# Two mixture-of-experts stages: gate weights applied with tokens on partitions instead of spread over feature rows

## The diff under test

- `spread_gates`, `turn_gates`, `cwt_*`, the spread copies and both `gather` steps go from the two stages, and so does the memset of `cwt`.
- ScalarE copies each pair's output out of PSUM with its bias (`keep_outputs`, `ACT.Identity`); TensorE turns it by 8 transposes of 128x128 (`turn_outputs`) into the fourth PSUM area; VectorE multiplies it there by the token-major gates, broadcast over the 64 features (`weigh`); GpSimd adds the two experts of a pair to `mem.h` in two additions (for the last pair VectorE does them, in halves).
- All pairs use one PSUM area `Y`. The units start after the fourth hidden chunk instead of the eighth, the ring of hidden chunks has 6 places instead of 10, and the last two units are cut into halves by columns.
- Elsewhere only fill counts change: 20 to 19 (moe1), 11 to 10 (moe2), 12 to 11 (moe3), 7 to 8 (attn2), 10 to 9 (attn3).

```diff
 # on_pool
-        nc.gpsimd.memset(cwt[:].bitcast(F32), 0.0).then_inc(S["cwt_zeroed"], 1)
+        for p in range(LAST):
+            pool.wait_ge(S["weighed"], p + 1)
+            for part in range(2):
+                if 2 * p + part:
+                    pool.wait_ge(S["added"], 2 * p + part)
+                nc.gpsimd.tensor_tensor(h_by_parity, h_by_parity, tokens_of(p, part), ALU.add).then_inc(S["added"], 1)
 # on_vector
-        cwt_vector(nc, dve, S, cwt, T)
-        for p in range(PAIRS - 1):
-            dve.wait_ge(S["experts"], p + 1)
-            dve.wait_ge(S["spread_ready"], p + 1)
-            nc.vector.scalar_tensor_tensor(wy[:, p], Y[p][:], b2[:, p:p + 1], cwb[:, p], ALU.add, ALU.mult
-                                           ).then_inc(S["weighed"], 1)
...
+        def weigh(p, tiles):
+            nc.vector.tensor_tensor(prod[:, p % 2, tiles], YT.rearrange("p (j e c) -> p j e c", e=2, c=C)[:, tiles],
+                                    gate.cw[:, tiles, 2 * p:2 * p + 2].unsqueeze(3).to_broadcast(
+                                        [128, tiles.stop - tiles.start, 2, C]), ALU.mult).then_inc(S["weighed"], 1)
+
+        for p in range(LAST):
+            dve.wait_ge(S["y_turned"], p + 1)
+            if p >= 2:
+                dve.wait_ge(S["added"], 2 * p - 2)
+            weigh(p, slice(0, TT))
+        dve.wait_ge(S["added"], 2 * LAST)
+        for r in range(2):
+            dve.wait_ge(S["y_turned"], LAST + 1 + r)
+            weigh(LAST, slice(4 * r, 4 * r + 4))
+            half = h_by_parity[:, r]
+            dve.wait_ge(S["weighed"], LAST + 1 + r)
+            nc.vector.tensor_tensor(half, half, tokens_of(LAST, 0)[:, r], ALU.add).then_inc(S["summed"], 1)
+            dve.wait_ge(S["summed"], r + 1)
+            nc.vector.tensor_tensor(half, half, tokens_of(LAST, 1)[:, r], ALU.add).then_inc(S["kept"], 1)
 # on_scalar
-        def spread(p):
-            act.wait_ge(S["spread_psum"], p + 1)
-            nc.scalar.activation(cwb[:, p], CB[:], ACT.Copy).then_inc(S["spread_ready"], 1)
...
+        def keep_outputs(p, at):
+            act.wait_ge(S["experts"], p + 1 + (at.start > 0))
+            nc.scalar.activation(ys[:, p % 2, at], Y[:, at], ACT.Identity, bias=b2[:, p:p + 1]).then_inc(S["ys_ready"], 1)
+
+        for n in range(3):
             evict(n)
         gate_scalar(nc, act, S, gate)
...
+        evict(3)
+        for u in range(1, UNITS):
+            for n in (2 * u + 2, 2 * u + 3):
+                if n < CHUNKS:
+                    evict(n)
+            if u % 2 and u < UNITS - 1:
+                p = u // 2
+                if p >= 2:
+                    act.wait_ge(S["y_turned"], p - 1)
+                keep_outputs(p, slice(0, L))
+        act.wait_ge(S["y_turned"], LAST - 1)
+        for r in range(2):
+            keep_outputs(LAST, cols(r))
 # on_tensor
+        def half_unit(u, r):
...
+        def unit(u):
+            if u == 0:
+                pe.wait_ge(S["gate"], 1)
+            elif u % 2 == 0:
+                pe.wait_ge(S["ys_ready"], u // 2)
+            pe.wait_ge(S["hid_ready"], 2 * u + 2)
+            half_unit(u, 0)
+            half_unit(u, 1).then_inc(S["experts" if u % 2 else "half_experts"], 1)
+
+        def turn_outputs(p, r):
             for k in range(TT // 2):
+                at = 512 * r + 128 * k
+                last = nc.tensor.transpose(YT[:, at:at + 128], ys[:, p % 2, at:at + 128], mem.ident[:])
             return last
...
         hidden(0)
         score_pairs(nc, pe, S, xt, w("wr"), SC)
-        for n in range(1, AHEAD):
+        for n in range(1, 4):
             hidden(n)
-        turn_gates(nc, pe, S, gate, mem, T)
-        for n in range(AHEAD, CHUNKS):
-            if n < AHEAD + PAIRS:
-                spread(n - AHEAD)
-            hidden(n)
-            if n == CHUNKS - 1:
-                pe.wait_ge(S["summed"], 2)
-                pe.wait_ge(S["hid_ready"], CHUNKS - 1)
-                for r in range(2):
-                    gather(0, r)
-            unit(n - AHEAD)
-        for r in range(2):
-            pe.wait_ge(S["weighed"], PAIRS + r)
-            gather(PAIRS - 1, r).then_inc(S["out_psum"], 1)
+        unit(0)
+        for u in range(1, UNITS - 2):
+            hidden(2 * u + 2)
+            hidden(2 * u + 3)
+            unit(u)
+            if u % 2 == 0:
+                turn(u // 2 - 1)
+        first, second = UNITS - 2, UNITS - 1
+        hidden(CHUNKS - 2)
+        hidden(CHUNKS - 1)
+        pe.wait_ge(S["ys_ready"], LAST)
+        turn(LAST - 1)
+        pe.wait_ge(S["hid_ready"], CHUNKS)
+        half_unit(first, 0)
+        half_unit(second, 0).then_inc(S["experts"], 1)
+        half_unit(first, 1)
+        pe.wait_ge(S["ys_ready"], LAST + 1)
+        pe.wait_ge(S["weighed"], LAST)
+        turn_outputs(LAST, 0).then_inc(S["y_turned"], 1)
+        half_unit(second, 1).then_inc(S["experts"], 1)
+        pe.wait_ge(S["ys_ready"], LAST + 2)
+        turn_outputs(LAST, 1).then_inc(S["y_turned"], 1)
```

More of the change, by code:

```diff
@@ L394, in __init__, with gate_vector @@
         self.parts = sb("cw_parts", [128, TT, 2, E], FR) if top2 else None
-def gate_vector(nc, dve, mem, S, gate, scores, bias):
+def gate_vector(nc, dve, mem, S, gate, scores, bias, whole=False):
     lg, m8, i8, dif, ex, wtop, hot, cw = gate.lg, gate.m8, gate.i8, gate.dif, gate.ex, gate.wtop, gate.hot, gate.cw
@@ L437, in gate_vector @@
         own()
-        step(nc.vector.tensor_tensor(cw[:], hot[:, 0], hot[:, 1], ALU.add))
+        ins = nc.vector.tensor_tensor(cw[:], hot[:, 0], hot[:, 1], ALU.add)
+        if whole:
+            ins.then_inc(S["weights_ready"], 1)
+            return
+        step(ins)
         own()
@@ L608, in stage_moe_wide @@
 def stage_moe_wide(nc, mem, ctx, stage, before):
-    PAIRS, CHUNKS, UNITS, AHEAD, RING = E // 2, 2 * E, E, 8, 10
+    PAIRS, CHUNKS, UNITS, RING = E // 2, 2 * E, E, 6
+    LAST = PAIRS - 1
     relu = stage == "moe1"
@@ L619, in stage_moe_wide, with cols, tokens_of @@
     hid = sb("hid", [128, RING, L])
-    cwt = sb("cwt", [128, L], FR)
-    cwb = sb("cwb", [128, PAIRS, L])
-    wy = sb("wy", [128, PAIRS, L])
+    ys = sb("ys", [128, 2, L])
+    prod = sb("prod", [128, 2, TT, 2, C])
     gate = Gate(sb, True)
     S = open_sems(nc, mem, stage, LN_SEMS + XT_SEMS + GATE_SEMS + (
-        "hidden", "hid_ready", "cwt_zeroed", "cwt_psum", "cwt_ready", "spread_psum", "spread_ready", "half_experts", "experts", "weighed",
-        "summed", "out_psum", "kept"))
+        "hidden", "hid_ready", "half_experts", "experts", "ys_ready", "y_turned", "weighed", "added", "summed", "kept"))
     HB, SC, T = mem.pairs[0:2], mem.bank[4:6], mem.bank[6:8]
-    CB = mem.pairs[3]
-    Y = (mem.pairs[2], mem.pairs[2], mem.pairs[3], mem.pairs[2])
-    OUT = mem.bank[0:2]
+    Y, YT = mem.pairs[2], mem.pairs[3]
     def chunk_of(n):
         return 4 * (n // 4) + 2 * (n % 2) + n // 2 % 2
-    def on_pool(pool):
-        nc.gpsimd.memset(cwt[:].bitcast(F32), 0.0).then_inc(S["cwt_zeroed"], 1)
+    def cols(r):
+        return slice(512 * r, 512 * r + 512)
+    def tokens_of(p, part):
+        return prod[:, p % 2, :, part].rearrange("p (r k) c -> p r k c", r=2)
+    h_by_parity = mem.h[:, 0].rearrange("p (k r) c -> p r k c", r=2)
+    def on_pool(pool):
+        for p in range(LAST):
[4 more added lines that the diff above has]
+                nc.gpsimd.tensor_tensor(h_by_parity, h_by_parity, tokens_of(p, part), ALU.add).then_inc(S["added"], 1)
     def on_vector(dve):
@@ L642, in on_vector @@
         pairs_vector(nc, dve, S, T, xt)
-        gate_vector(nc, dve, mem, S, gate, mem.pairs[2].rearrange("p (r x) -> p r x", r=2)[:, :, 0:TT // 2 * E], w("br"))
-        cwt_vector(nc, dve, S, cwt, T)
-        for p in range(PAIRS - 1):
-            dve.wait_ge(S["experts"], p + 1)
-            dve.wait_ge(S["spread_ready"], p + 1)
-            nc.vector.scalar_tensor_tensor(wy[:, p], Y[p][:], b2[:, p:p + 1], cwb[:, p], ALU.add, ALU.mult
-                                           ).then_inc(S["weighed"], 1)
[L650 to L654, removed]
@@ L655, in on_vector @@
-        p = PAIRS - 1
-        dve.wait_ge(S["spread_ready"], p + 1)
-        for r in range(2):
[L658 to L661, removed]
-        for r in range(2):
[L663 to L666, removed]
+        gate_vector(nc, dve, mem, S, gate, mem.pairs[2].rearrange("p (r x) -> p r x", r=2)[:, :, 0:TT // 2 * E], w("br"),
+                    whole=True)
@@ new lines, in on_vector @@
+        dve.wait_ge(S["weights_ready"], 1)
+        def weigh(p, tiles):
[7 more added lines that the diff above has]
+            weigh(p, slice(0, TT))
@@ L681, in evict @@
                                  bias=b1[:, chunk:chunk + 1]).then_inc(S["hid_ready"], 1)
-        def spread(p):
-            act.wait_ge(S["spread_psum"], p + 1)
-            nc.scalar.activation(cwb[:, p], CB[:], ACT.Copy).then_inc(S["spread_ready"], 1)
-        for n in range(2):
+        def keep_outputs(p, at):
```

(54 more changed lines are left out.)

## What the kernel has to compute

```python
# L1 (L2 the same with gelu, and a softmax over the two best logits)
gate_scores = jnp.einsum('bsd,ed->bse', x, Wg) + bg
topk_scores, topk_idx = jax.lax.top_k(gate_scores, 2)
topk_probs = jax.nn.softmax(topk_scores, axis=-1)
combine = jnp.sum(topk_probs[..., None] * one_hot(topk_idx, E), axis=-2)
out = zeros_like(x)
for e in range(8):
    h = relu(jnp.einsum('bsd,hd->bsh', x, W1[e]) + b1[e])    # 64 -> 256
    y = jnp.einsum('bsh,dh->bsd', h, W2[e]) + b2[e]          # 256 -> 64
    out = out + combine[..., e:e+1] * y
h = h + moe(layernorm(h))                                    # the residual outside
```

## Where the time went without the edit

| | before |
|---|---|
| time, median of 3 (lowest to highest) | 352.56 us (352.45 to 353.44) |
| the profiled execution: time / span of its slowest core | 351.85 us / 350.1 us |
| spans of the 8 cores | 343.5 to 350.1 us |
| PE busy over the span | 311.9 us (89%) |
| DVE (VectorE) busy | 181.2 us (52%) |
| ACT (ScalarE) busy | 153.1 us (44%) |
| POOL (GpSimd) busy | 39.5 us (11%) |

### One profiled run, no edit

One profiled execution on the slowest core, in us unless ns is written; L12 is line 12 of the kernel. 1 busy time (PEld: TensorE's weight loads), 2 busy tenths in 40 slices (PEclk: granted clock), 3 DMA queues, 4 the chain that ended last, 5 costly groups with the idle time before them and its releaser, 6 DMA issues. The chain is left out here.

```text
span 350.1 us, 4932 instructions; the slowest of 8 cores (343.5 to 350.1 us)
## 1 busy us (share of the span) xinstructions
PE 311.9 (89%) x1814; PEld 200.7 (57%) x1814; DVE 181.2 (52%) x603; ACT 153.1 (44%) x295; POOL 39.5 (11%) x58
## 2 busy tenths in 40 slices
PE   3899989999689998999886999889998998999991
PEld 3667988874267673322553678333257687787440
DVE  0088898165555574025344665401435998661454
ACT  1057576535162237753243565666325320445230
POOL 9103245210030000000000000000002000000040
PEclk9999999999989999999989999999998999998797
DMA  7996000000000000000000000000000000000001
GB/s 152 308 322 246 3 1 2 2 0 0 3 1 2 0 1 2 1 0 0 2 0 0 2 0 3 0 2 0 0 0 3 1 2 0 0 2 0 0 0 31
DMA packets 4874, 9.56 MB, mean 27 GB/s; under 512 B 1009, under 2 KB 3825, under 8 KB 4594
## 3 DMA queue, kind: packets, MB, share of 16 engines
q1 hardware_dynamic: 3490, 8.13, 7.4%
q10 hardware_dynamic: 1360, 1.11, 1.5%
HBM read 8.98 MB, written 0.26 MB: 26 GB/s over the span
## 5 line engine op out<-in xcount | busy, mean ns | idle before, releaser
L182 PE MATMUL banks<-zeros 128*128 128x256 f32 x372 | 94.0, 407 | 6.0 <-PEq L195 5.1
L182 PEld LDWEIGHTS banks<-zeros 128*128 128x128 f32 x372 | 73.0, 202 | 21.5 <-issue 8.3
L478 PE MATMUL banks<-moe_xt,img_moe 64*128 64x512 f32 x152 | 41.3, 635 | 3.4 <-ACT moe_hid L680 1.8
L680 ACT ACTIVATE moe_hid<-banks,img_moe 128x1024 f32<-128x1024 f32 x32 | 35.0, 1111 | 20.3 <-PE banks L478 19.7
L723 PE MATMUL banks<-moe_hid,img_moe 128*64 128x512 f32 x128 | 31.0, 605 | 0.0
L175 ACT ACT_TABLE_LOAD x17 | 21.8, 1283 | 15.2 <-PEq L195 15.0
L478 PEld LDWEIGHTS banks<-moe_xt,img_moe 64*128 64x128 f32 x152 | 11.8, 185 | 23.9 <-ACT moe_hid L680 16.7
L648 DVE SCALAR_TENSOR_TENSOR moe_wy<-banks,img_moe,moe_cwb 128x1024 f32<-128x1024 f32 x6 | 7.7, 1284 | 33.1 <-PE banks L723 33.1
L161 ACT ACTIVATE ve<-mv,eps 128x4 f32<-128x4 f32 x20 | 5.9, 297 | 39.1 <-DVE mv L140 39.1
L723 PEld LDWEIGHTS banks<-moe_hid,img_moe 128*64 128x64 f32 x128 | 7.8, 136 | 19.9 <-issue 18.2
L893 PE MATMUL banks<-img_moe,moe_hid 128*128 128x512 f32 x32 | 16.6, 672 | 0.0
(11 more groups left out here) (292 smaller groups left out, 501.8 us busy)
## 6 DMA issues: line engine op xcount, KB each, us to landing
img_moe<-image_moe SPq DMA_DIRECT2D x2, 1582.0 KB, 19.9
img_moe<-image_moe SPq DMA_DIRECT2D x1, 937.0 KB, 21.0
img_moe<-image_moe SPq DMA_DIRECT2D x1, 710.0 KB, 12.8
raw<-x ACTq DMA_DIRECT2D x2, 256.0 KB, 8.9
raw<-x SPq DMA_DIRECT2D x2, 256.0 KB, 9.6
img_attn<-image_attn SPq DMA_DIRECT2D x1, 451.0 KB, 19.5
img_attn<-image_attn SPq DMA_DIRECT2D x1, 434.0 KB, 12.2
img_attn<-image_attn SPq DMA_DIRECT2D x1, 385.0 KB, 13.4
```

The source lines that it names most:

```text
L182: nc.tensor.matmul(bank[:, 0:256], mem.zeros[:, 0:128], mem.zeros[:], start=True, stop=True)
L478: last = nc.tensor.matmul(banks[:, 512 * r:512 * r + 512], w1[rows_of(r), 128 * chunk:128 * chunk + 128], xt[rows_of(r), 0:512], start=Tru ...
L680: nc.scalar.activation(hid[:, n % RING], HB[n % 2][:], ACT.Relu if relu else ACT.Gelu, bias=b1[:, chunk:chunk + 1]).then_inc(S["hid_ready" ...
```

## A guess before measuring

The prediction took TensorE to pace both wide MoE stages: 8.5 us of removed blocks less 4.4, 1.2 and 0.2 is 2.7 us a stage, 5.4 for both, so 347.2 us, with a range of 344.6 to 350.8.

## Measured

The edit saved 1.6% of the run time.

The kernel takes 348.40 us after the change (median of 10 runs) against 353.81 us before (10 runs); the ratio is 0.9841, 95% interval [0.9802, 0.9881], that is 4.2 to 7.0 us less, 5.6 in the middle.

The account below looks back on a forecast made before the run.

Parts of the forecast that it names:

- TensorE sets the pace: Both wide MoE stages: TensorE has hardly a gap, so stage time is the sum of its blocks and a tail.
- The earlier start of the units only changes the order: Both wide MoE stages: starting units earlier was given no gain; the 16 hidden chunks and 8 units stay.
- 26 us of copies: ScalarE in a wide MoE stage: some 26 us of copies in a stage of 39.
- Removed blocks, 8.5 us a stage less 4.4 for the turns: TensorE, each stage: 1.88 us wait, four spreads (2.7), two gathers of 2.0 go; four turns of 1.1 us come.
- The longer tail, 1.2 us: Stage end: about 3 us after the last half unit against 2.6 before; waits give back about 1.2 us.
- 0.2 for GpSimd: Stage end: GpSimd's last two additions, 1.26 us each, cost 0 to 0.5 us; 0.2 in the sum.
- Sum: 2.7 us a stage predicted: Each wide MoE stage: 8.5 less 4.4, less 1.2, less 0.2 is 2.7 us saved, 5.4 for both.
- The longer idle tail lowers TensorE's clock: Next stage: the longer idle tail lowers TensorE's clock, part of the slower case losing 4 us a stage.
- the rival: Slower kernel: output-area hold-ups and a lowered clock lose 4 us a stage, giving 355 us; slower by over 0.3%: 0.08.
- a hold-up of 1 us at the single output area: Copying a pair's outputs delays the next pair's first unit and next hidden chunks by 1 us each time.
- The fill counts move nothing: Altered fill counts: they move nothing by themselves.

## Afterwards

### Why the prediction was right, and where its steps missed

**Main cause.** The kernel got faster by 5.6 us because each of the two wide MoE stages, which TensorE paces, takes 38.94 us instead of 42.46, together 7.04 us less; a part of that is given back behind them. With the order of the work put back alone (units from the eighth hidden chunk, chunk and unit in turn) a stage took 40.80 us: so 1.66 us of the 3.52 come from applying the gates with tokens on partitions, with the new end of the stage, and 1.86 us from the new order.

**TensorE sets the pace: right.** The stages shrank by what its blocks and its waits for ScalarE shrank. By the distance of starts, in us (core 1, rounded to 0.1):

| block | before | after |
|---|---|---|
| hidden chunks with the gate scores and their waits | 18.4 | 16.7 |
| units | 15.0 | 14.9 |
| gates' transposes, spreads, first gather | 6.5 | none |
| turns, with a wait of 0.4 | none | 4.1 |
| the end behind the last unit | 2.6 | 3.2 |

That TensorE "has hardly a gap" was not so in the first eight chunks before: there it waited for ScalarE's copies, 0.2 to 0.4 us at a time.

**"The earlier start of the units only changes the order": wrong, and the step that failed.** It was priced at nothing, and the new order (units from the fourth chunk, and two chunks at a time) is worth 1.86 us a stage. The first eight chunks before ran at the pace of ScalarE, which has to empty one of two PSUM areas before the next chunk may start: two chunks cost 2.35 us there, and 1.92 between units after. After, only four chunks run at that pace, and units fill TensorE's time while ScalarE empties. Single chunks between units cost 2 x 1.06 us, two in a row 1.92, and these cover ScalarE's 1.11 us copy of the outputs. With two chunks and two units at a time, but the first unit still behind the eighth chunk, the stage took 40.07 us: 0.73 us is the pairing, 1.13 the early start. The 26 us of copies that the prediction gave ScalarE were 21.8 in this stage; that sum over the stage hid that ScalarE set the pace at its start.

**Removed blocks, 8.5 us a stage less 4.4 for the turns: right.** The removed ones measured 8.4 in the trace, and a turn of eight transposes 1.02 to 1.10 us where 1.1 was estimated.

**The longer tail, 1.2 us, and 0.2 for GpSimd: too small.** The prediction's own figures give more than 1.2: about 3 us less half a turn (0.55) is 2.45, against the 0.6 left of 2.6 without the gather, so 1.85. Measured were 2.0: from the last half unit's end to the last addition 3.24 us less half a turn (0.58) is 2.66, against 2.60 less a gather (1.92), 0.68. And TensorE waits 0.39 us for the last hidden chunk's copy ahead of the split units, which the sum did not have. GpSimd's additions took 1.27 us each and cost about nothing. The gate path so brought 1.66 us a stage where the sum had 2.7. The Trainium skill, in "GPSIMD Engine Reference", section "Elementwise — side-by-side cycle accounting", puts a two-input operation at about 2.6 cycles an element at 1.2 GHz, by which these 512 elements would take an estimated 1.11 us before dispatch; the trace agrees, with 1.27 us for the whole instruction.

**Sum: 2.7 us a stage predicted, 3.52 measured.** That 5.4 us were forecast and 5.6 measured for the kernel is luck: the order brought 1.86 us a stage that the sum had at nothing, the gate path brought 1.0 less than it had, and behind the stages a loss met the larger gain. In the mean of the eight cores of the two profiled executions the two attention stages took 1.4 and 0.7 us more and moe3 1.1, against the 7.04 gained. The first two are the clock, as the run with a filled tail shows; moe3 ran at a lower clock too (0.88 in core 1, where it took 28.85 us, against 1.00 in the core that took 25.7), but what lowered it there stays open.

**"The longer idle tail lowers TensorE's clock": this part of the rival came true.** The prediction named it in its case for a slower kernel and had nothing for it in the sum. The other half of that case, a hold-up of 1 us at the single output area, did not come: the copy lies under a pair of chunks. After the change TensorE is idle for 0.79 us, does 0.66 us of transposes and is idle for 2.74 us up to the next stage (1.58 before). In core 1 the clock fell in that idle time; the next stage's start had 0.62 in the mean, its fill (16 matmuls on zeros) took 6.32 us, and that start 8.36 us instead of 6.25. With matmuls on zeros added in the tail alone the same fill took 3.69 us and the start 6.28 us at a clock of 1.00, the two attention stages together 3.2 us less than in the kernel after, and the median core 338.7 us instead of 342.8. The Trainium skill, in "TensorE: Matmul & The Clock Gate", section "What's actually happening", says that the chip sets this clock by how busy the engine has recently been, at 1.2 or 2.4 GHz; the run with the filled tail agrees, since with the idle time filled the stretch ran at 1.00.

**"The fill counts move nothing": nearly.** The one shorter fill ahead of moe2 gives 0.4 us (39.89 us to 39.49 in the rest of that stretch), as there the fill itself holds up the transposes. The longer one in attn2 costs about as much where the clock is low. With the five old counts put back, a core at the full clock took 0.39 us more from moe1 to moe2, and one at the low clock 0.03 us more.

### What to carry to other kernels

When one engine paces a stage and another empties its PSUM areas, the order of the blocks is a price of its own: put independent work of the pacing engine where it would wait for an area, and count blocks by the distance of their starts in the order that they will have, not in the order that they had. A change that leaves TensorE idle for longer at the end of a stage can lose part of its gain in the stage behind it: look at the granted clock there, and at fill work that was sized for the full clock and holds up the real work at the lower one. Filler in the tail pays only if it ends with the other engines; filler that holds up the barrier takes back what it gives.

### What the runs showed of the hardware

- Two groups of hidden-chunk matmuls (64 rows by 128 columns) in a row take 1.92 us where two single ones between units (128 by 64) take 2 x 1.06; two units in a row took 3.59 us (143.67 to 147.26 in the run with pairs) where two single ones take 2 x 1.87. So following a block by one of its own kind saved 0.20 and 0.15 us here; what in the change of shape costs this was not separated.
- An idle time of 1.58 us before the next stage went with the half clock in three of eight cores of one execution, and 0.79 plus 2.74 us in seven of eight. Filled, none of 16 cores (eight of each kernel) showed it there. It is no certainty: with the same unfilled tail and the units from the eighth chunk in pairs, all eight cores took longer behind moe1 (46.7 us or more, against 45.8 filled), but three of eight took 52.6 us behind moe2, as with the tail filled.
- The same fill of 16 matmul records of 256 columns ran 3.69 us at the full clock and 6.32 us at a mean clock of 0.58.
